# Products of position and frequency on ScalarE, unsummed scaled states, and other PSUM banks for the last group

**Profiler page.** The page is one execution under the profiler, slowest core; times in us unless marked ns, Lnnn a source line. Parts: engine busy times, 40 slices in busy tenths (PEclk is TensorE's granted clock), DMA queues, the critical chain, the costliest instruction groups (busy, mean ns, idle before and its releaser), DMA issues.

```text
span 626.7 us, 15220 instructions
## 1 busy us (share of the span) xinstructions
PE 548.2 (87%) x6077; PEld 416.0 (66%) x6077; DVE 512.5 (82%) x1235; ACT 402.7 (64%) x676; POOL 152.2 (24%) x207
## 2 busy tenths in 40 slices
PE   2105199999989989999999999999999999999995
PEld 1004188888877557777777776777777777776674
DVE  4998999999974888778878878888888898888455
ACT  2679457777335387767667677676676766767652
POOL 0798432220000222222122121130212212212101
PEclk9655579999999999999999999999999999999998
DMA  6910325555586512033232233214313323100112
GB/s 214 348 33 1 108 55 133 148 141 143 154 235 203 173 35 76 27 102 92 86 101 68 81 95 105 76 34 135 110 35 101 95 82 102 43 12 22 35 35 69
DMA packets 72067, 61.76 MB, mean 99 GB/s; under 512 B 2049, under 2 KB 69825, under 8 KB 72001
## 3 DMA queue, kind: packets, MB, share of 16 engines
q1 hardware_dynamic: 72000, 60.83, 31.7%
HBM read 52.17 MB, written 8.65 MB: 97 GB/s over the span
## 4 chain that ended last, share of the span: by engine, by line
PE 61%; DVE 4%; POOL 1%; ACT 1%; issue 0%; DVEq 0%; POOLq 0%
PE ps_f L1200 25%; PE ps_a L1183 25%; PE ps_z L1162 6%; PE ps_yT L1151 2%; PE ps_hT L1172 2%; POOL rstd_c L976 1%; DVE xres L1323 1%; DVE stats_c L1329 0%; DVE hT L1359 0%; ACT big L1019 0%; DVE stats_c L1289 0%; DVE zproj L1283 0%; DVE a L1364 0%; DVE big L1302 0%; DVE small_c L1261 0%
## 5 line engine op out<-in xcount | busy, mean ns | idle before, releaser
L1200 PE MATMUL ps_f<-big,a 128*128 128x256 f16 x1536 | 187.3, 273 | 0.0
L1183 PE MATMUL ps_a<-hT,big 128*128 128x512 f16 x768 | 186.2, 379 | 0.1
L1200 PEld LDWEIGHTS ps_f<-big,a 128*128 128x128 f16 x1536 | 151.3, 98 | 28.0
L1036 ACT ACTIVATE a<-ps_a,b_now 128x512 f16<-128x512 f32 x128 | 88.0, 687 | 121.1 <-PE ps_a L1183 120.5
L1364 DVE TENSOR_TENSOR a<-big,a 128x512 f16<-128x512 f32 x128 | 87.1, 688 | 70.3 <-ACT big L1039 69.8
L976 POOL TENSOR_TENSOR rstd_c<-var,minus_half_c 128x4 f32<-128x4 f32 (+1 forms) x52 | 62.5, 1202 | 333.5 <-DVE var L1271 333.5
L1183 PEld LDWEIGHTS ps_a<-hT,big 128*128 128x128 f16 x768 | 75.2, 98 | 64.3 <-DVE hT L1359 0.4
L1039 ACT ACTIVATE big<-ps_a,b_now 128x512 f32<-128x512 f32 x128 | 87.2, 681 | 0.0
L443 PE MATMUL psT<-constants,tab 128*128 128x128 f32 x96 | 19.4, 335 | 51.8 <-DVE tab L623 41.9
L443 PEld LDWEIGHTS psT<-constants,tab 128*128 128x128 f32 x96 | 12.5, 166 | 56.4 <-DVE tab L623 42.6
L1162 PE MATMUL ps_z<-wp,yT 128*128 128x256 f16 x384 | 47.2, 273 | 1.5 <-DVE yT L1275 0.8
(11 more groups left out here) (196 smaller groups left out, 853.5 us busy)
## 6 DMA issues: line engine op xcount, KB each, us to landing
big<-in_L_ffn_w_dram SPq DMA_DIRECT2D x16, 1024.0 KB, 5.4
big<-in_L_attn_x_dram SPq DMA_DIRECT2D x8, 1024.0 KB, 11.9
big<-kpad SPq DMA_DIRECT2D x8, 1024.0 KB, 8.0
temps<-kpad SPq DMA_DIRECT2D x8, 1024.0 KB, 8.1
trig<-in_L_attn_x_dram SPq DMA_DIRECT2D x16, 512.0 KB, 5.6
out_dram<-big SPq DMA_DIRECT2D x15, 512.0 KB, 2.9
b<-in_L_ffn_b_dram SPq DMA_DIRECT2D x8, 128.0 KB, 4.7
kpad<-big SPq DMA_DIRECT2D x32, 4.0 KB
```

What stands on the lines that cost most here:

```text
L1036: act.activation(a16[:, k % 2, 0, f], ps_a[:, f % A_BANKS], ACT.Gelu_apprx_tanh, scale=1.0 / W_SCALE, bias=b)
L1183: last = pe.matmul(ps_a[:, f % A_BANKS], w1[k // 2][:, wk, h, f * P:(f + 1) * P], hT[:, k % 2, xk, h].rearrange("p t n -> p (t n)"), start ...
L1200: last = pe.matmul(ps_f[:, r, t], a16[:, k % 2, ak, f, tokens], w2[k // 2][:, wk, f], start=(t == 0 and f == 0 and n == 0), stop=(t == 1 a ...
```

**Timings so far.**

| what | number |
|---|---|
| time of a call, median of 3 | 633.2 us (631.82 to 634.02) |
| the profiled execution, its time and its span | 628.51 us, 626.7 us |
| busy share of the span: PE, DVE, ACT, POOL | 87%, 82%, 64%, 24% |
| 125 to 145 us (20 us): PE, DVE, ACT busy | 19.38, 18.87, 14.91 us |
| 185 to 205 us (20 us): PE, DVE, ACT busy | 19.03, 10.44, 9.22 us |
| L476, states, x768 from 88 to 205 us: mean | 216 ns |
| L663, 128x128 add of the recurrence, mean | 292 ns |
| L659, 128x256 product of the recurrence, mean | 423 ns |
| L644, 128x448 sum of the scaled parts, mean | 733 ns |
| L1019, ACT, 128x256 with a scale and a bias for each partition, mean | 593 ns |
| L515, five filler matmuls on PE at 171.78 us | 0.99 us |
| L443, turned table on PE at 175.53 us: idle before it, for ACT | 1.33 us |

**Reference program.**

```python
x = x + layernorm(s4d(layernorm(x)))     # x: 8 x 1024 x 256
x = x + layernorm(ffn(layernorm(x)))     # 8 experts, 256 -> 1024 -> 256, gelu

def s4d(x, log_dt, log_A_real, A_imag, C_real, C_imag, W, b):
    dtA = (-exp(log_A_real) + 1j * A_imag) * exp(log_dt)[:, None]        # 256 x 32
    C = (C_real + 1j * C_imag) * (exp(dtA) - 1) / A
    K = 2 * einsum('dn,dnl->dl', C, exp(dtA[:, :, None] * t)).real       # t = 0..1023
    y = causal_convolution(x, K)                                         # by FFT
    return gelu(y) @ W.T + b
```

**Patch.** Three things are changed in the mixer. For groups 3 to 7 the product of position and frequency is made on ACT, in eight activations of 128x64 for each group (`turn_counts`), after the sines of the group before; DVE's product of 128x512 stays for groups 0 to 2. The two scaled parts of the states stay apart in `sprod`: `scaled` has only the product, and `recurrence` adds the parts chunk by chunk, a 128x256 add and a 128x128 add in each of six steps where there were two 128x128 adds, and one 128x128 add ahead of them. The rows of the last group go to the banks of `psT`, `psK` and `psZ`, so `within(7)` has no wait for the gelu of group 6. Beside that DVE's `lower_k` of the next group stands right behind the recurrence from round 1 on (before: in round 6 only), ACT's `upper_k` of group 7 stands behind its second evacuation, and the filler matmuls of PE are cut to one batch of eight at the end.

```diff
-        SCALE_STEPS, REC_STEPS, TRIG_STEPS, MAG_STEPS = 4, 3 * (C - 2), 5, 7
+        SCALE_STEPS, REC_STEPS, TRIG_STEPS, MAG_STEPS = 2, 3 * (C - 2) + 1, 5, 7
...
+            def turn_counts(g):
+
+                act.wait_ge(frac_step, phased(g - 1))
+                for q in range(GQ):
+                    act.activation(turns[:, q], tcol, ACT.Copy, scale=freq[:, g * GQ + q:g * GQ + q + 1]).then_inc(counted, 1)
...
             trigonometry(2)
+            turn_counts(ON_ACT)
             for g in range(G + 1):
-                if g + 1 == G - 1:
-                    upper_k(g + 1)
                 for i in range(ROUNDS):
                     if there(g + 1):
                         evacuate(g + 1, i)
+                        if i == 1 and g + 1 == G - 1:
+                            upper_k(g + 1)
...
                 if there(g + 3):
                     trigonometry(g + 3)
+                if there(g + 4):
+                    turn_counts(g + 4)
...
                 for j in range(J):
-                    if g >= 1:
+                    if 1 <= g < G - 1:
                         pe.wait_ge(gelu_done, J * g - J + j + 1)
                     for q in range(HQ, GQ):
-                        pe.matmul(psY[:, j, q], toeps_full[g % 2][:, J * q + j], xn[:, g * GC + J * q + j],
+                        pe.matmul(rows_of(g, j)[:, q], toeps_full[g % 2][:, J * q + j], xn[:, g * GC + J * q + j],
...
             def turned_states(g):
-                if g == G - 1:
-                    keep_clock_of_k(g, 5)
...
-                if g >= G - 2:
-                    keep_clock(3 if g == G - 2 else 8)
+            keep_clock(8)
...
-                tt(turns[:], tcol.unsqueeze(1).broadcast_to([P, GQ, HT]),
-                   freq[:, group(g)].unsqueeze(2).broadcast_to([P, GQ, HT]), ALU.mult).then_inc(frac_step, 1)
-                dve.wait_ge(frac_step, 3 * g + 1)
+                if g < ON_ACT:
+                    tt(turns[:], tcol.unsqueeze(1).broadcast_to([P, GQ, HT]),
+                       freq[:, group(g)].unsqueeze(2).broadcast_to([P, GQ, HT]), ALU.mult).then_inc(frac_step, 1)
+                    dve.wait_ge(frac_step, 3 * g + 1)
+                else:
+                    dve.wait_ge(counted, GQ * (g - ON_ACT) + GQ)
+                    dve.wait_ge(frac_step, 3 * ON_ACT + 2 * (g - ON_ACT))
...
-                    tt(to, parts[:, :, :, 0], parts[:, :, :, 1], ALU.add).then_inc(scale_step, 1)
...
+                tt(zg[:, :, :, 0].rearrange("p q k b -> p k q b"), sprod[:, :, :, 0, 0], sprod[:, :, :, 1, 0],
+                   ALU.add).then_inc(rec_step, 1)
...
-                    for e in range(2):
-                        dve.wait_ge(rec_step, n + 3 * c - 2 + e)
-                        tt(zg[:, :, :, c], zg[:, :, :, c], rprod[:, :, :, e].rearrange("p k q b -> p q k b"),
-                           ALU.add).then_inc(rec_step, 1)
+                    dve.wait_ge(rec_step, n + 3 * c - 1)
+                    tt(both, both, sprod[:, :, :, :, c].rearrange("p k q e b -> p (k q e) b"), ALU.add).then_inc(rec_step, 1)
+                    dve.wait_ge(rec_step, n + 3 * c)
+                    tt(zg[:, :, :, c].rearrange("p q k b -> p k q b"), rprod[:, :, :, 0], rprod[:, :, :, 1],
+                       ALU.add).then_inc(rec_step, 1)
...
                 recurrence(g, range(1, C - 1))
-                if g == G - 2:
+                if g >= 1 and there(g + 1):
                     lower_k(g + 1)
...
-                    if g + 1 < G - 1:
+                    if g == 0:
                         lower_k(g + 1)
                     scaled(g + 1)
                     lower_x(g + 1)
```

More of the change, by code:

```diff
@@ L117, in mixer @@
         z = big[:, 0:(C - 1) * D].rearrange("p (s q k c b) -> p s q k c b", s=2, c=C - 1, q=GQ, k=2)
-        sprod = big[:, row:row + (C - 1) * D].rearrange("p (h k q c) -> p h k q c", h=2, k=2, q=GQ)
+        sprod = big[:, row:row + (C - 1) * D].rearrange("p (k q e c b) -> p k q e c b", k=2, q=GQ, e=2, c=C - 1)
         spare = big[:, 7 * row:8 * row]
@@ L134, in mixer, with rows_of @@
         banks = psY[:].rearrange("p j q c -> p j (q c)")
+        last_banks = [psT[:].rearrange("p q k t -> p (q k t)"), psK[:], psZ[:, 0], psZ[:, 1]]
+        def rows_of(g, j):
+            if g == G - 1:
+                return last_banks[j].rearrange("p (q c) -> p q c", c=CB)
+            return psY[:, j]
         ps_par = banks[:, 0, 0:5 * Q].rearrange("p (k q) -> p k q", k=5)
@@ L160, in mixer @@
             sem("gelu_done"))
-        SCALE_STEPS, REC_STEPS, TRIG_STEPS, MAG_STEPS = 4, 3 * (C - 2), 5, 7
+        counted = sem("counted")
+        SCALE_STEPS, REC_STEPS, TRIG_STEPS, MAG_STEPS = 2, 3 * (C - 2) + 1, 5, 7
         EARLY, LATE, WEIGHTS_AT, SCALING_AT, CARRIES_AT = 28, 17, 14, 24, 34
@@ L175, in there, with phased @@
             return 0 <= g < G
+        ON_ACT = 3
+        def phased(g):
+            return 3 * g + 3 - max(0, g + 1 - ON_ACT)
         SOON = range(C - 1)
@@ L270, in magnitudes @@
                     if k == 6 and g >= 4:
-                        pool.wait_ge(scale_step, SCALE_STEPS * (g - 3) + 2)
+                        pool.wait_ge(scale_step, SCALE_STEPS * (g - 3) + 1)
                     tt(mag[:, g % 2, :, P - 2 * n:P - n], mag[:, g % 2, :, P - n:P],
@@ L326, in _ @@
         def _(act):
+            def turn_counts(g):
+                act.wait_ge(frac_step, phased(g - 1))
+                for q in range(GQ):
+                    act.activation(turns[:, q], tcol, ACT.Copy, scale=freq[:, g * GQ + q:g * GQ + q + 1]).then_inc(counted, 1)
             def trigonometry(g):
-                act.wait_ge(frac_step, 3 * g + 3)
+                act.wait_ge(frac_step, phased(g))
                 if g >= 1:
@@ L342, in gelu @@
                 act.wait_ge(y_ready, J * g + j + 1)
-                act.activation(xn[:, g * GC + j:(g + 1) * GC:J], psY[:, j], ACT.Gelu,
+                act.activation(xn[:, g * GC + j:(g + 1) * GC:J], rows_of(g, j), ACT.Gelu,
                                scale=1.0 / K_SCALE).then_inc(gelu_done, 1)
@@ L470, in states @@
                 if i % 2 == 0 and g >= 1:
-                    pe.wait_ge(scale_step, SCALE_STEPS * (g - 1) + 2 * (i // 2) + 1)
+                    pe.wait_ge(scale_step, SCALE_STEPS * (g - 1) + i // 2 + 1)
                 for q in range(2 * i, 2 * i + 2):
@@ L488, in within @@
                 pe.wait_ge(toep_in[g % 2][1], 16 * (g // 2) + 16)
+                if g == G - 1:
+                    pe.wait_ge(tin_ready, ROUNDS * G)
+                    pe.wait_ge(k_lo, G)
+                    pe.wait_ge(scale_step, SCALE_STEPS * G)
                 for j in range(J):
-                    if g >= 1:
+                    if 1 <= g < G - 1:
                         pe.wait_ge(gelu_done, J * g - J + j + 1)
                     for q in range(HQ, GQ):
-                        pe.matmul(psY[:, j, q], toeps_full[g % 2][:, J * q + j], xn[:, g * GC + J * q + j],
+                        pe.matmul(rows_of(g, j)[:, q], toeps_full[g % 2][:, J * q + j], xn[:, g * GC + J * q + j],
                                   start=(q == HQ), stop=False, skip_group_check=True)
@@ L499, in within @@
                         for tk, xk in TERMS:
-                            last = pe.matmul(psY[:, j, q], toeps[g % 2][:, J * q + j, :, tk], xg[:, g % 2, xk, J * q + j],
+                            last = pe.matmul(rows_of(g, j)[:, q], toeps[g % 2][:, J * q + j, :, tk], xg[:, g % 2, xk, J * q + j],
                                              start=False, stop=False, skip_group_check=True)
@@ L504, in keep_clock @@
             def keep_clock(n):
-                pe.wait_ge(scale_step, SCALE_STEPS * G)
+                pe.wait_ge(gelu_done, J * (G - 1))
                 for _ in range(n):
[L508 to L515, removed]
+                    pe.matmul(banks[:, 0], sh["wp"][:, 0, 0, 0:P], sh["wp"][:, 0].rearrange("p k d -> p (k d)"),
                               start=True, stop=True, skip_group_check=True)
@@ L524, in between @@
                             rows = slice(N * j, N * j + N)
-                            last = pe.matmul(psY[:, j, q, B:CB], tabs[g % 3][rows, k, q],
+                            last = pe.matmul(rows_of(g, j)[:, q, B:CB], tabs[g % 3][rows, k, q],
                                              z[rows, g % 2, q, k].rearrange("p c b -> p (c b)"), start=False,
@@ L602, in phases @@
                 if g >= 1:
-                    dve.wait_ge(frac_step, 3 * g)
+                    dve.wait_ge(frac_step, phased(g - 1))
                     dve.wait_ge(trig_step, TRIG_STEPS * g)
-                tt(turns[:], tcol.unsqueeze(1).broadcast_to([P, GQ, HT]),
-                   freq[:, group(g)].unsqueeze(2).broadcast_to([P, GQ, HT]), ALU.mult).then_inc(frac_step, 1)
-                dve.wait_ge(frac_step, 3 * g + 1)
+                if g < ON_ACT:
[5 more added lines that the diff above has]
+                    dve.wait_ge(frac_step, 3 * ON_ACT + 2 * (g - ON_ACT))
```

(21 more changed lines are left out.)

**Estimate beforehand.** PE was taken to set the pace, tied to a loop through ACT and DVE. Losses of 7.6 us less 2.5 us at the end gave +5.1 us, shaded to +4: 637.2 us, range 630.5 to 642.0.

**Effect.** The kernel now needs 0.73% more time.

The kernel became slower: 636.76 us (median of 14 runs, 633.56 to 640.57) after 633.32 us (median of 14, 628.46 to 637.68). The ratio is 1.0073, with a 95% interval of 1.0046 to 1.0100, so about 4.6 us, or 3.4 us by the two medians. The profiled one of before (628.51 us) is among its quickest, that of after (636.57 us) stands near the middle of its own, so the two traces lie 8.1 us apart by their spans, more than the medians do. What the traces show is one execution of each kernel.

A forecast was written before the change was run, and what follows sets the result against it.

The forecast's parts named there:

- VectorE's lighter round doesn't count: Mixer rounds: DVE gets nearly 1 us less work a round, but PE does not wait for DVE, so no gain.
- The eight activations at 0.25 us each, 2.0 us a group: ACT, between the sines and the first evacuation: eight overlapped 128x64 activations estimated at 0.25 us each, 2.0 us a group.
- 2.0 us lost ahead of the first round: Ahead of the mixer's first round, where PE already waits for ACT's evacuation: PE loses 2.0 us.
- 1.4, 2.0 and 2.2 us lost in rounds 1 to 3, nothing later: Mixer rounds: PE loses about 1.4, 2.0 and 2.2 us in rounds 1 to 3, nothing in later rounds.
- 2.5 us back at the end: Mixer's end: shrinking fillers, 1.33 us wait and gelu wait are worth about 2.8 us, 2.5 after weight transfers.

**Why the prediction was right, and where its steps missed.**

The forecast was 637.2 us, slower, because eight small activations on ScalarE would lengthen a loop through VectorE and back that sets when TensorE may go on. It took 636.76 us, and the direction, the time and the main mechanism held. Three terms of the sum were mis-sized, and that the time came within 0.5 us of the forecast is in part luck: by the traces the change cost 8.1 us, against a sum of 5.1 that was shaded to 4 without a reason. The medians differ by only 3.4 us, as the kernel before, traced at 628.51 us, has its median at 633.32.

**The main cause.** In rounds 1 to 3 two parts of the change close a loop between them. VectorE's low part of the short kernel, moved ahead of the tables, makes the tables and phases wait for ScalarE's copy (VectorE idle for 2.4 to 2.8 us a round, where it had not waited). So the sines start no earlier although VectorE has less to do, and the eight products on ScalarE, 2.0 us a group, stand in full ahead of the first evacuation, for which TensorE waits 1.7 to 2.0 us. It takes both parts. With the products alone put back on VectorE the kernel took 629.26 us, with the low part alone put back behind the phases 629.89 us, each some 7 us under the changed kernel's 636.76 and under the kernel before (0.9947 and 0.9932 of it). In the second of these ScalarE did the same products in the same 2.0 us and was idle before the evacuation all the same.

**VectorE's lighter round doesn't count.** This held as long as VectorE had to wait: what it saved turned into waiting. Where the loop is gone it does not hold: with the products alone put back on VectorE a round took 15.8 us and with both main parts put back 15.6, and VectorE, which then did not wait in rounds 2 and 3, was busy for all of it. The size of the saving, nearly 1 us a round, was too high: round 1 of the changed kernel is 15.3 us of work (101.58 to 116.84 us) where it had been 15.5, because the first add of the recurrence takes 1.13 us there and not 0.3 (see below).

**The eight activations at 0.25 us each, 2.0 us a group.** This held: 2.01 us for the eight.

**2.0 us lost ahead of the first round.** This was wrong: the first evacuation of group 1 came 0.21 us later. The products were there and ran, but the sines ahead of them started at 74.65 us instead of 76.35, because VectorE no longer sums the scaled parts of group 0 ahead of the phases of group 2. The step reckoned with VectorE's savings only inside the rounds.

**1.4, 2.0 and 2.2 us lost in rounds 1 to 3, nothing later.** Measured in the traces: 1.3, 2.5 and 3.1, and 0.8 in round 4, where no products are left but VectorE still waits 2.75 us for the copy. The loop was right; what was missing is that TensorE's clock fell behind each of the three waits (0.68 to 0.72 granted). With filler matmuls in these waits the clock stayed at 1.00 and the evacuation of group 6 came 2.6 us earlier, so a third of the 7.8 us that group 6 is late is the clock, in the traced executions.

**2.5 us back at the end.** In the traces this failed. The last group's rows came 4.4 us later than before, where group 6 had been 7.8 us late, so they did gain on the rounds; but the feed-forward started 8.1 us late, and the end gave back nothing. The rows of group 7 took 11.0 us instead of 8.9, with a granted clock of 0.75 towards their end, and the weights' conversions on ScalarE held the last gelu for another 1.4 us. With the first weights transferred earlier that hold went, but the rows took 13.4 us at a mean clock of 0.63. In the other four traces without filler matmuls ahead of the last group its rows took 12 to 17 us; in the one with three of these fillers put back they took 10.0, at the full clock.

The medians leave open whether the end fails as a rule. With the low part alone put back the traced rounds ran as before (group 6 at 156.94 us, before at 157.00), and yet the median, 629.89 us, lay 3.6 us under that of the kernel before beside it (0.9932, with an interval of 0.9892 to 0.9971), a gain that may come from the end. With both main parts put back none was measured (633.03 us, 0.9975, 0.9929 to 1.0022). The medians with the three fillers and without (628.12 and 629.89 us) lie too near each other to prove the fillers' worth.

**What stays open:** where the clock falls in the executions that have no trace. The record has the mean granted clock of each, and the time goes with it: of 22 further executions of the kernel before, the six under 630 us have 0.950 to 0.953 and the four above 637 us 0.934 to 0.937. So the clock is the likely cause of the scatter, but which stretch loses it, and why the fillers in the waits of rounds 1 to 3, which won 2.6 us in the traced rounds, left the median at 638.83 us, isn't shown.

**What to carry to other kernels.**

Before work goes to an engine that has idle time, look at what ends that idle time: here ScalarE's 2 us a round were free only as long as VectorE's phases came early, and a second edit, which alone did not make the kernel slower (629.26 us), made them come late. A wait moved forward on an in-order engine should be checked for the loop that it closes: follow it from its releaser through every engine until it returns, and add the lengths. And what looks like a filler to be cut may hold the clock: look at the granted clock of the stretch behind it.

**What the runs showed of the hardware.**

TensorE's clock stayed at the lower level for 15 us while the engine was busy all the time, without a gap (189 to 204 us in the kernel with both parts put back, 0.50 granted, 15.00 of 15.00 us busy). What preceded it was a pause of 0.74 us. In the kernel before a wait of 1.33 us at 175 us, behind five fillers, had no such effect: 1.00 was granted from 175 to 189 us. Nor had a pause of 0.66 us behind three fillers of 128x512, with the low part put back: 1.00 from 187 to 198 us.

A VectorE add was longer beside GpSimd's work. The first add of the recurrence, 128x128, takes 1.13 us while GpSimd makes its magnitudes, and 0.28 us in a round in which GpSimd has nothing left to do. Timeline of DVE and of POOL in the changed kernel:

```profile
108.24 1.13 DVE L670 TENSOR_TENSOR big<-big 128x128 f32<-128x128 f32 x1
...
161.99 0.28 DVE L670 TENSOR_TENSOR big<-big 128x128 f32<-128x128 f32 x1
```

```profile
104.21 5.01 POOL L285 TENSOR_TENSOR mag<-mag,powers 128x8 f32<-128x8 f32 x7 [12.64 <-DVE tab L643]
```

GpSimd's seven products run to about 109.2 us, and the long add ends at 109.4. The Trainium skill ("SBUF — State Buffer", SBUF: two separate sides) says that VectorE, with two operands in SBUF, and GpSimd lock a shared pair of ports for a whole instruction, so that the other one blocks; the trace agrees, with the 0.85 us that the add was longer. So does the trace with the products put back on VectorE: there GpSimd's last product ended at 123.21 us, ahead of that add at 124.21, which took 0.28 us, and VectorE's 128x1024 product that ran beside GpSimd took 1.93 us instead of 1.22. No run here took GpSimd's work away to test it.
